# Attention in a decoder layer: each head of a pair in its own half of TensorE's rows

## The diff under test

Each head now has its own 64 rows of the array: three for the negated maximum, six times eight for the products of parts, and in the cross attention three for the mask. Query rows hold no zeros any more and have half the size; the clearing of them at the start is gone. A matmul reads 51 or 54 rows from row 0 or row 64. Grains are ordered so that a grain of one head stands beside a score product of the other. A score bank now holds one head over two key tiles, instead of both heads over one, and is filled by two products of 256 columns; the last, odd tile is filled by one product for each head. In the first attention the bias products now precede the score products in a bank. The turned maxima lie in rows 0 and 64, and are copied head by head; in the second self attention ScalarE copies one and VectorE the other. Context keys are stored in DRAM in the order of the rows, with one part twice and the mask beside them.

```diff
-TERMS_Q = (0, 0, 0, 1, 1, 2)
-TERMS_K = (0, 1, 2, 0, 1, 0)
...
+HALF, ROW_TERMS, ROW_MASK = 64, 3, 51
+SELF_ROWS, CROSS_ROWS = 51, 54
+SLOT_Q, SLOT_K = (2, 1, 0), (1, 2, 0)
+RUNS_Q = ((2, 0), (0, 1), (1, 1))
+RUNS_K = ((0, 1), (1, 1), (1, 1))
...
-            nc.gpsimd.memset(k.QP[:, 6:, :, :].bitcast(F32), 0.0).then_inc(cleared_pool, 1)
...
-            nc.vector.memset(k.QP[:, 0:6, :, :].bitcast(F32), 0.0).then_inc(cleared_v, 1)
...
+def load_terms(k, sp, dram, rows, runs, c, sem):
+
+    place, tokens = 2 * HD * PAIRS * TOK, slice(512 * c, 512 * (c + 1))
+    for s in range(2):
+        for i, (first, step) in enumerate(runs):
+            r = HALF * s + ROW_TERMS + 2 * HD * i
+            src = bass.AP(tensor=dram.ap().tensor, offset=first * place + s * HD * PAIRS * TOK + 512 * c,
+                          ap=[[step * place, 2], [PAIRS * TOK, HD], [TOK, PAIRS], [1, 512]])
+            sp.dma_start(rows[r:r + 2 * HD, :, tokens], src).then_inc(sem, 16)
...
 # phase_self
-            copy(k.QP[ROW_M:ROW_M + 3, p:p + 2, :, b * S:(b + 1) * S],
-                 PM[:, :].bitcast(BF16)[ROW_M:ROW_M + 3, :].rearrange("r (j s n) -> r j s n", j=2, s=2)
-                 ).then_inc(m_rows, 1)
+            for s in heads:
+                rows = slice(HALF * s, HALF * s + 3)
+                last = copy(k.QP[rows, p:p + 2, b * S:(b + 1) * S],
+                            PM[:, :].bitcast(BF16)[rows, 0:2 * S].rearrange("r (j n) -> r j n", j=2))
+            last.then_inc(done, 1)
...
+            def grain_product(u, i, bank, qt):
+
+                b, p = batch_of(2 * u + i // 2)
+                a, rows = b * S + 128 * qt, half(1 - i % 2)
+                last = nc.tensor.matmul(bank[:, S * qt:S * (qt + 1)], k.QP[rows, p, a:a + 128],
+                                        k.KP[rows, p, b * S:(b + 1) * S], start=True, stop=True)
+                if qt == QT - 1:
+                    last.then_inc(grain_made, 1)
...
-                last = nc.tensor.matmul(bank[:, :], k.KP[:, p, a:a + 128], k.QP[:, p, :, b * S:(b + 1) * S],
-                                        start=True, stop=not bias)
                 for part in range(2 if bias else 0):
...
+                    nc.tensor.matmul(bank[:, :], k.FLIP[:, :], both, start=(part == 0), stop=False)
+                ahead = wait_for_grain(u + 2, i) if u + 2 < UNITS else None
...
+                for t in range(QT):
+                    a = b * S + 128 * t
+                    last = nc.tensor.matmul(bank[:, S * t:S * (t + 1)], k.KP[half(s), p, a:a + 128],
+                                            k.QP[half(s), p, b * S:(b + 1) * S], start=not bias,
+                                            stop=(not bias or t == QT - 1))
+                    if t == QT - 1:
+                        last.then_inc(s_ready, 1)
+                    if u + 2 < UNITS:
+                        grain_product(u + 2, i, ahead, t)
...
+            heads = (0, 1) if bias else (0,)
+            run(act_plan, {"s": exponentials, "o": read_sums,
+                           "m": lambda u, i: copy_maxima(nc.scalar.copy, act, u, heads, m_rows)})
...
-                actions["m"] = lambda u, i: copy_maxima(nc.vector.tensor_copy, v, u)
+                actions["m"] = lambda u, i: copy_maxima(nc.vector.tensor_copy, v, u, (1,), m_rows_second)
...
 # cross attention
+        if t % T == T - 2:
+            plan.append(("h", T - 1, t // T))
...
+def grain_order(chunks):
+
+    rest = [[(s, qt, u, a, w) for qt in range(QT) for u, (a, w) in enumerate(chunks)] for s in range(2)]
+    order, half = [], 0
+    for what, i, _ in cross_plan(PAIRS - 1):
+        if what == "s":
+            half = 1 - i % 2 if i < NTILES - 1 else 0
+        if what == "g":
+            order.append((rest[half] or rest[1 - half]).pop(0))
+            half = 1 - half
+    return order
...
-                nc.tensor.matmul(GRAIN[n % NG][:, 0:w], k.QP[:, p, s, b * S + 128 * qt:b * S + 128 * (qt + 1)],
-                                 k.KP[:, p, a:a + w], start=True, stop=True).then_inc(m_ready, 1)
...
+                nc.tensor.matmul(GRAIN[n % NG][:, 0:w], k.QP[half, p, b * S + 128 * qt:b * S + 128 * (qt + 1)],
+                                 k.KP[half, p, a:a + w], start=True, stop=True).then_inc(m_ready, 1)
...
-                bank = take_bank("s", g, t)
-                nc.tensor.matmul(bank[0:rows[t], :], k.KP[:, p, 128 * t:128 * t + rows[t]],
-                                 k.QP[:, p, :, b * S:(b + 1) * S], start=True, stop=True).then_inc(s_ready, 1)
...
+                if i == T - 1:
+                    pe.wait_ge(first_half, g + 1)
+                    tile_product(g, i, 1, bank_of("s", g, i), 1).then_inc(s_ready, 1)
+                    return
+                bank = take_bank("s", g, i)
+                tile_product(g, i - i % 2, i % 2, bank, 0)
+                tile_product(g, i - i % 2 + 1, i % 2, bank, 1).then_inc(s_ready, 1)
+
+            def tile_product(g, t, s, bank, at):
+                b, p = batch_of(g)
+                half = slice(HALF * s, HALF * s + CROSS_ROWS)
+                return nc.tensor.matmul(bank[0:rows[t], S * at:S * (at + 1)], k.KP[half, p, 128 * t:128 * t + rows[t]],
+                                        k.QP[half, p, b * S:(b + 1) * S], start=True, stop=True)
+
+            def last_tile(g, i):
+                tile_product(g, i, 0, take_bank("s", g, i), 0).then_inc(first_half, 1)
...
-                nc.scalar.copy(k.QP[ROW_M:ROW_M + 3, p, :, b * S:(b + 1) * S],
-                               bank_of("m", g, i)[:, :].bitcast(BF16)[ROW_M:ROW_M + 3, 0:2 * S]
-                               .rearrange("r (s n) -> r s n", s=2)).then_inc(m_rows, 1)
+                for s in range(2):
+                    half_m = slice(HALF * s, HALF * s + 3)
+                    last = nc.scalar.copy(k.QP[half_m, p, b * S:(b + 1) * S],
+                                          bank_of("m", g, i)[:, :].bitcast(BF16)[half_m, 0:S])
+                last.then_inc(m_rows, 1)
...
-                for r, parts in K_RUNS:
-                    sp.dma_start(k.KP[r:r + TROWS * parts, p, 0:N],
-                                 dC[bass.ds(b * per_batch, TROWS * parts), p, :]).then_inc(kp_in[p], 16)
-                sp.dma_start(k.KP[ROW_MASK:ROW_MASK + 3, p, 0:N],
-                             k.dMask.ap()[:, bass.ds(b * NCTX, NCTX)]).then_inc(kp_in[p], 16)
+                for s in range(2):
+                    for r, first, places in ((ROW_TERMS, 0, 4), (ROW_TERMS + 4 * HD, 2, 3)):
+                        sp.dma_start(k.KP[HALF * s + r:HALF * s + r + HD * places, p, 0:N],
+                                     dC[b, first:first + places, s, :, p, :]).then_inc(kp_in[p], 16)
...
-            k.QP = k.sb("QP", [128, PAIRS, 2, TOK], BF16, stack=st)
+            k.QP = k.sb("QP", [128, PAIRS, TOK], BF16, stack=st)
```

More of the change, by code:

```diff
@@ L211, in _ @@
             sp.dma_start(k.dU.ap().rearrange("a h n -> h a n"), fu[:, :, :].bitcast(F32)).then_inc(stored, 16)
[L213 to L217, removed]
+            for h in range(2):
+                sp.dma_start(k.QP[HALF * h:HALF * h + 3, :, :].bitcast(F32), zeros(k, [3, PAIRS])).then_inc(stored, 16)
+                sp.dma_start(k.KP[HALF * h:HALF * h + 3, :, :].bitcast(F32),
+                             zeros(k, [3, PAIRS], ones=True)).then_inc(stored, 16)
             sp.wait_ge(mask_split, 4)
@@ L368, in load_queries @@
 def load_queries(k, sp, n, c, sem):
[L370 to L374, removed]
-def load_keys(k, sp, n, c, sem):
-    dK, tokens = k.dK[n].ap().rearrange("a s d p n -> (a s d) p n"), slice(512 * c, 512 * (c + 1))
-    for r, parts in K_RUNS:
-        sp.dma_start(k.KP[r:r + TROWS * parts, :, tokens], dK[0:TROWS * parts, :, tokens]).then_inc(sem, 16)
+    load_terms(k, sp, k.dQ[n], k.QP, RUNS_Q, c, sem)
+def load_keys(k, sp, n, c, sem):
+    load_terms(k, sp, k.dK[n], k.KP, RUNS_K, c, sem)
+def load_terms(k, sp, dram, rows, runs, c, sem):
[6 more added lines that the diff above has]
+            sp.dma_start(rows[r:r + 2 * HD, :, tokens], src).then_inc(sem, 16)
 def phase_projections(k, name, bq, bk, bv):
@@ L423, in _ @@
                 bias = (bq if what == "q" else bk)
-                for out in (xf[:, i % 4, :], parts[:, int(what == "k"), 0, 512 * c:512 * (c + 1)]):
+                slot = SLOT_K if what == "k" else SLOT_Q
+                for out in (xf[:, i % 4, :], parts[:, int(what == "k"), slot[0], 512 * c:512 * (c + 1)]):
                     last = nc.scalar.activation(out, k.RING[4 + i % 4], ACT.Identity,
@@ L442, in split_items @@
                     split_lower(eng, ns, split[which], 3 * (turn[i] - 1),
-                                [parts[:, int(what == "k"), a, 512 * c:512 * (c + 1)] for a in range(3)],
+                                [parts[:, int(what == "k"), slot, 512 * c:512 * (c + 1)]
+                                 for slot in (SLOT_K if what == "k" else SLOT_Q)],
                                 xf[:, i % 4, :])
@@ L465, in _ @@
```

(92 more changed lines are left out.)

54 lines of the change are left out of this document (25 added, 29 removed).

## The program it belongs to

```python
x = x + self_attention_with_relative_bias(layernorm(x))    # 16 heads, 256 keys
h = layernorm(x)
c = cross_attention(h, ctx, mask)                          # 16 heads, 1601 keys
h = layernorm(c @ co_w + co_b + h) * g + be
s = self_attention(h)                                      # 16 heads, 256 keys
h = layernorm(s @ so_w + so_b + h) * g + be
h = layernorm(gelu(h @ fi_w + fi_b) @ fo_w + fo_b + h) * g + be
x = x + h
x = x + experts(layernorm(x))                              # top 2 of 8
# each attention: softmax(q k^T / sqrt(8) + bias or mask) v
```

## Baseline

| what | before |
|---|---|
| time, median of 3 runs | 1449.9 us |
| profiled execution, its time / its span | 1448.9 us / 1447.1 us |
| TensorE matmul busy, instructions | 1256.1 us (87%), 10756 |
| VectorE busy | 1047.6 us (72%) |
| ScalarE busy | 879.2 us (61%) |
| GpSimd busy | 365.7 us (25%) |
| DMA moved | 88.49 MB |
| mean granted TensorE clock | 0.939 of full speed |

### Profiler output for the unedited kernel

How to read it: one execution, slowest core, us unless ns; L and a number is a source line. 1 busy time by engine, 2 the same in 40 slices (tenths; PEclk the granted TensorE clock), 3 DMA queues, 4 the chain that set the end, 5 groups by cost and what they waited for, 6 DMA issues and landing times. The chain is left out here.

```text
span 1447.1 us, 30621 instructions
## 1 busy us (share of the span) xinstructions
PE 1256.1 (87%) x10756; PEld 684.6 (47%) x10756; DVE 1047.6 (72%) x2812; ACT 879.2 (61%) x1649; POOL 365.7 (25%) x784
## 2 busy tenths in 40 slices
PE   2479999769999999999999999998469986877994
PEld 1236555424444444444444444444235544546884
DVE  6456767477887878788787878884869975565665
ACT  0346666428777777777778777785336662553553
POOL 3211111133114040220404113002312213114662
PEclk9779999979999999999999999999779997977997
DMA  2592000364312112021210302000273002211113
GB/s 72 134 245 59 2 2 2 65 196 85 97 33 80 27 58 67 29 89 39 76 34 24 97 11 80 28 2 1 60 150 63 2 2 88 88 30 30 47 48 108
DMA packets 73952, 88.49 MB, mean 61 GB/s; under 512 B 8736, under 2 KB 61160, under 8 KB 73801
## 3 DMA queue, kind: packets, MB, share of 16 engines
q1 hardware_dynamic: 71305, 81.42, 21.6%
q0 software_dynamic: 2496, 5.12, 1.3%
HBM read 64.00 MB, written 22.50 MB: 60 GB/s over the span
## 5 line engine op out<-in xcount | busy, mean ns | idle before, releaser
L1151 DVE TENSOR_REDUCE MG<-bank 128x1 f32<-128x401 f32 (+1 forms) x1024 | 516.7, 565 | 84.7 <-PE bank L952 80.5
L1073 ACT ACTIVATE PT<-bank 128x512 f32<-128x512 f32 (+1 forms) x624 | 339.9, 597 | 84.3 <-PE bank L960 83.6
L952 PE MATMUL bank<-KP,QP 128*128 128x401 bf16 (+1 forms) x1024 | 317.8, 340 | 12.1 <-DVE MG L1151 9.3
L960 PE MATMUL bank<-QP,KP 128*128 128x512 bf16 (+1 forms) x832 | 313.8, 379 | 1.4 <-ACT PT L1073 1.0
L976 PE MATMUL bank<-PT,VP 128*9 128x256 f32 (+1 forms) x2688 | 202.6, 365 | 0.9 <-ACT XT L1073 0.9
L952 PEld LDWEIGHTS bank<-KP,QP 128*128 128x128 bf16 x1024 | 94.5, 97 | 154.4 <-DVE MG L1151 75.6
L1226 POOL TENSOR_TENSOR MP<-MN,ZERO 128x4 bf16<-128x4 f32 x128 | 26.4, 206 | 505.9 <-DVE MN L1158 500.9
L624 PE MATMUL bank<-KP,QP 128*128 128x256 bf16 x512 | 103.2, 287 | 50.1 <-PEq L109 38.5
L1073 ACT ACTIVATE XT<-bank 128x512 f32<-128x512 f32 (+1 forms) x208 | 117.4, 598 | 40.9 <-PE bank L960 40.9
L960 PEld LDWEIGHTS bank<-QP,KP 128*128 128x128 bf16 (+1 forms) x832 | 81.9, 99 | 83.6 <-ACT PT L1073 20.9
L689 ACT ACTIVATE XT<-bank 128x512 f32<-128x512 f32 x128 | 74.4, 606 | 74.3 <-PE bank L640 50.7
(11 more groups left out here) (260 smaller groups left out, 2070.7 us busy)
## 6 DMA issues: line engine op xcount, KB each, us to landing
ctx_k_parts<-KPARTS SPq DMA_DIRECT2D x24, 400.2 KB, 3.4
KP<-ctx_k_parts SPq DMA_DIRECT2D x64, 150.1 KB
QP<-q_parts SPq DMA_DIRECT2D x144, 64.0 KB
KP<-ctx_k_parts SPq DMA_DIRECT2D x64, 100.1 KB
U<-bias_parts SPq DMA_DIRECT2D x16, 384.0 KB, 7.5
CN<-in_ctx SPq DMA_DIRECT2D x8, 768.0 KB
RAW<-in_w_gate_up SPq DMA_DIRECT2D x8, 512.0 KB, 4.5
KP<-ctx_k_parts SPq DMA_DIRECT2D x64, 50.0 KB
```

Of the source, the lines that this page charges most:

```text
L952: nc.tensor.matmul(GRAIN[n % NG][:, 0:w], k.QP[:, p, s, b * S + 128 * qt:b * S + 128 * (qt + 1)], k.KP[:, p, a:a + w], start=True, stop=Tr ...
L960: nc.tensor.matmul(bank[0:rows[t], :], k.KP[:, p, 128 * t:128 * t + rows[t]], k.QP[:, p, :, b * S:(b + 1) * S], start=True, stop=True).the ...
L1073: nc.scalar.activation(PT[n % NP][0:rows[t], :], bank_of("s", g, t)[0:rows[t], :], ACT.Exp).then_inc(exp_done, 1)
L1151: nc.vector.tensor_reduce(MG[:, g % 4, 2 * s + qt, u % 4:u % 4 + 1], GRAIN[n % NG][:, 0:w], AX.X, ALU.max).then_inc(m_read, 1)
```

## A guess before measuring

It took VectorE's maxima as the largest load in the cross attention, most of the run, and TensorE as the first self attention's limit. Savings of 45 + 0 + 5 + 2 = 52 us gave 1398 us, between 1350 and 1442.

## On the chip

Run time went up by 4.1%.

The changed kernel took 1512.8 us (median of 9 runs, 1506.83 to 1520.18) where the kernel before took 1454.1 us beside it (median of 10): a ratio of 1.041, 95% interval 1.0387 to 1.0432, some 59 us slower. The profiled execution spans 1515.9 us against 1447.1 us.

A forecast was written before the change was run, and what follows sets the result against it.

The forecast's parts named there:

- 45 us saved: Cross attention: neighbouring products in different halves overlap, freeing at best 174 us of TensorE; gain capped by VectorE's 84.7 us idle, half expected.
- an overlap of 0.2 us a step: First self attention, where TensorE is the limit: overlap could save about 0.2 us in each of 128 steps; net counted zero.
- two more drains: First self attention: full-height bias products alternating with half-height ones cost two more drains a step, of 0.1 to 0.17 us.
- 5 us were expected: Second self attention: VectorE, full with 1.0 us idle, hands half of a copy to ScalarE; an estimated 5 us less.
- The dropped clears: Start of the kernel: clears no longer needed, saving 2 us.
- The way to the other side: Both attentions: halves don't overlap, 256 and about 190 drains remain at some 0.13 us, about 1505 us; slower given 0.14.

## Review

### Why the prediction was wrong

**The main cause, and the step that failed.** The prediction added up products, copies and drains (waits of TensorE for its running products when the height of the next ones differs), and had no term for loading the queries and keys, though the diff rewrites every one of those loads. That missing term is what made the kernel slower. Each new load takes its 16 rows as two runs of 8, so its source begins with a dimension of 2; one chunk of 512 tokens then took 35 us instead of 12, at 47 GB/s and a DMA share of 0.14, about two of the 16 engines. Both self attentions start on these loads and then wait for later ones: the stretches ahead of them grew by 29.0 and 17.6 us, and they themselves by 12.6 and 18.2 us. Cutting each load into two of 8 rows, with nothing else changed, took the kernel from 1512.8 to 1440.1 us; giving the sources of the kernel before such a dimension of 2, with TensorE's work untouched, took that from 1452.6 to 1527.0 us. Either way 73 to 74 us hang on it, and without it the change is a gain of 12.5 us (ratio 0.9918, 0.9887 to 0.9949); with the rows of every load laid out in one run it took 1434.4 us, a gain of 18 us (0.9865).

**The cross attention: right mechanism, size too large.** The prediction had products of different halves run side by side, and 45 us saved, half of VectorE's 84.7 us of idle. They do start at the same time (a score and a maxima product both at 701.71 us). With all products read from one half of the rows, seven pair steps at the full clock took 73.3 us instead of 69.3, so the overlap is worth 4.0 us a batch; the kernel before took 72.6 us for them. With the slow loads the stage gained 7.7 us; with the rows of every load laid out in one run it gained 24.3 us. The term was about twice too large. VectorE's waits show how much of its idle went. All 128 reductions of one batch, grouped by form (busy us, mean ns | idle before them), before (499 to 585 us) and with the rows in one run (506 to 586 us):

```profile
L1151 DVE TENSOR_REDUCE MG<-bank 128x1 f32<-128x401 f32 x96 | 50.1, 566 | 8.3 <-PE bank L952 8.0
...
L1151 DVE TENSOR_REDUCE MG<-bank 128x1 f32<-128x398 f32 x32 | 18.0, 562 | 2.7 <-PE bank L952 2.5
```

```profile
L1227 DVE TENSOR_REDUCE MG<-bank 128x1 f32<-128x401 f32 x96 | 48.3, 567 | 5.8 <-PE bank L1011 5.8
...
L1227 DVE TENSOR_REDUCE MG<-bank 128x1 f32<-128x398 f32 x32 | 16.8, 565 | 2.0 <-PE bank L1011 2.0
```

Its idle time fell from 11.0 to 7.8 us a batch, and the batch from 86.3 to 82.5 us; 7.8 us of waiting remain, and over the whole stage 68.0 of the 84.7 us. The prediction had allowed for such a remainder, in the bursts of value products and in ScalarE's work, but guessed its size; which of the two holds the rest was not tried.

**The first self attention: counted as zero, and near it.** The prediction set an overlap of 0.2 us a step (one bank of scores) against two more drains, and counted nothing. A batch went from 22.54 to 22.31 us. The whole stage, with its loads cut into loads of 8 rows, still took 204.7 us instead of 201.4: its first batch took 52.2 us instead of 49.1 and its last 15.3 instead of 13.8, and why was not tried. With all products in one half a batch took 25.57 us, so the overlap saves 3.26 us a batch, 0.2 us in each of its 16 steps, and the new arrangement costs 3.03 us without it. By an estimate most of that lies at the changes between full and half height. A bias product starts 0.20 us after the last half-height product (257.25 to 257.45), where like follows like after 0.12 us (257.13 to 257.25); a half-height product starts 0.32 us after the bias product ahead of it (256.81 to 257.13), where in the kernel before a full-height one did after 0.24 us (199.37 to 199.61). That is 0.16 us a step, 2.6 us a batch. That these delays are drains is argued, not shown.

The Trainium skill has the overlap on the page "TensorE: Matmul & The Clock Gate", section "Part 3: Packing small matmuls — row/col tiling": products in different row groups run concurrently. The equal starts of a score and a maxima product at 257.13 us agree.

**The second self attention: right where the loads were on time.** 5 us were expected from handing half a copy to ScalarE; undisturbed batches went from 15.55 to 14.85 us, which would be 5.6 us over eight. The whole stage, with loads of 8 rows, took 127.1 us instead of 130.4, a gain of 3.3 us. That the copy is what gained it was not tried apart from the overlap. In the changed kernel the waits for loads, up to 10.67 us at once, buried it.

**The start: the saving came, and more was lost behind it.** The dropped clears were to save 2 us. VectorE's had taken 10.30 us and held up its first copy; without it that copy came at 10.94 us instead of 13.64, and the bias table's store was issued at 15.08 us instead of 17.71. But the first statistics of the norm began at 32.59 us instead of 28.28. What ends the setup is the queue's wait for the mask's store, 13.6 us instead of 7.3, behind four fills of three rows each, 384 KB instead of 288 KB in two fills; the DMA share from 20 to 32 us is 0.17. That those fills are the reason was not tried. Even with loads of 8 rows the first self attention began 9.9 us later than before (80.7 instead of 70.8 us).

**The way to the other side.** The prediction named 1505 us for a slower outcome, near the measured 1512.8 us, but for another reason: that the halves don't overlap and the drains remain. The overlap is there, and with nothing but the loads cut in two, and every change of height still in place, the kernel is faster than before. The near number is chance.

### What to carry to other kernels

When a change lays operands out anew, price its transfers as carefully as its arithmetic: read the outermost dimension of the source of each load, and compare GB/s and DMA share in the stretch where they run. Rows that are loaded together should lie in one run in DRAM, or be loaded by one transfer for each run; a small outer dimension shows as a low share beside a queue that issues without a pause. And when an engine is relieved that shares a chain of waits with others, the saving is what the next one can take: here 4.0 us a batch, where TensorE alone had 2.7 us a pair to give, some 22 us a batch by an estimate.

### What the runs showed of the hardware that was not expected

With all products in one half of the rows TensorE lost its clock although it had more to do. Its windows when that began, and later in the same batch when the clock came back (PE busy, then the others, granted clock, DMA share, GB/s):

```profile
480.00:490.00 10.00, 10.00 (x122) 5.87 (x124) 6.79 (x15) 8.04 (x17) 0.81 (x4) 1.00 0.13 44
490.00:500.00 10.00, 8.70 (x66) 4.14 (x57) 7.04 (x12) 4.45 (x9) 0.00 (x0) 0.70 0.14 46
500.00:510.00 10.00, 10.00 (x62) 4.36 (x63) 4.73 (x10) 5.45 (x10) 0.82 (x4) 0.50 0.10 33
...
560.00:590.00 30.00, 30.00 (x167) 15.35 (x166) 13.79 (x33) 13.28 (x24) 1.64 (x8) 0.50 0.31 115
595.00:623.00 28.00, 28.00 (x324) 16.02 (x324) 23.07 (x49) 22.76 (x48) 2.45 (x12) 1.00 0.12 40
```

The granted clock fell from 1.00 (2.4 GHz) to 0.50 (1.2 GHz) in a stretch where TensorE was busy 8.70 of 10 us, at the end of a batch, and stayed there though it was busy 10.00 of 10 us; from 595 to 623 us it was 1.00 again, after a stretch in which TensorE had been busy all the time. The average over most batches was 0.62 to 0.63, and these took 133 us instead of 82.5. The changed kernel passes the same places at 0.98 to 1.00. The cause was not tried.

Loads whose source began with a dimension of 2 moved 47 GB/s at a DMA share of 0.14, about two of 16 engines, in the changed kernel as in the kernel before with its sources in two runs, whether a load held 16 rows or 48. Loads of 8 rows, whose source began with a dimension of 8, moved 91 GB/s at 0.48.
